# A ViT tower kernel: patch embedding with the weights stationary, and the MLP normalisation split over two engines

**Profiler page.** One profiled execution on the slowest core, in us unless ns is written; L12 is line 12 of the kernel. 1 busy time (PEld: TensorE's weight loads), 2 busy tenths in 40 slices (PEclk: granted clock), 3 DMA queues, 4 the chain that ended last, 5 costly groups with the idle time before them and its releaser, 6 DMA issues. The chain is left out here.

```text
span 3522.5 us, 92289 instructions
## 1 busy us (share of the span) xinstructions
PE 3037.4 (86%) x28678; PEld 2228.2 (63%) x28678; DVE 2154.8 (61%) x5829; ACT 1921.5 (55%) x3776; POOL 1750.5 (50%) x1982
## 2 busy tenths in 40 slices
PE   8969999987999998889999897999998767782685
PEld 8946666665666666656666574666666566672463
DVE  1137777654777775547777563777775598886200
ACT  0027777674677776647777583677766543340221
POOL 0055555265555544555555164455535666671677
PEclk9959999987899999969999896999998888785797
DMA  6633333201333330033333102333330001111233
GB/s 226 219 55 88 87 85 84 64 1 29 82 87 84 84 86 8 1 76 86 86 87 87 36 1 43 84 85 84 84 72 1 2 24 35 36 47 14 48 59 40
DMA packets 222758, 227.60 MB, mean 65 GB/s; under 512 B 54136, under 2 KB 220494, under 8 KB 222542
## 3 DMA queue, kind: packets, MB, share of 16 engines
q1 hardware_dynamic: 210952, 216.20, 25.5%
q0 software_dynamic: 11264, 8.66, 1.8%
q10 hardware_dynamic: 326, 0.15, 0.0%
HBM read 49.98 MB, written 17.51 MB: 19 GB/s over the span
## 5 line engine op out<-in xcount | busy, mean ns | idle before, releaser
L815 DVE TENSOR_REDUCE negmax<-ps 99x4 f32<-99x792 f32 x1024 | 1005.3, 982 | 320.6 <-PE ps L586 314.8
L426 ACT ACTIVATE probs<-ps 99x792 f32<-99x792 f32 x1024 | 847.4, 828 | 327.2 <-PE ps L569 298.1
L569 PE MATMUL ps<-Q,K 49*99 49x198 f32 x4096 | 450.0, 299 | 54.9 <-ACT probs L426 54.8
L602 PE MATMUL ps<-probs,V 99*32 99x198 f32 (+1 forms) x8192 | 468.0, 347 | 3.7 <-ACT probs L426 3.7
L586 PE MATMUL ps<-K,Q 48*99 48x198 f32 x4096 | 385.3, 267 | 26.6 <-DVE negmax L815 18.2
L569 PEld LDWEIGHTS ps<-Q,K 49*99 49x99 f32 x4096 | 264.2, 166 | 221.9 <-ACT probs L426 84.6
L372 POOL CAST hi<-xqk 128x396 fp32r<-128x396 f32 x256 | 131.9, 515 | 534.1 <-ACT xqk L445 518.7
L586 PEld LDWEIGHTS ps<-K,Q 48*99 48x99 f32 x4096 | 275.9, 169 | 42.7 <-DVE negmax L815 30.5
L602 PEld LDWEIGHTS ps<-probs,V 99*32 99x32 f32 (+1 forms) x8192 | 219.7, 112 | 104.2 <-ACT probs L426 4.6
L374 POOL TENSOR_TENSOR lo<-xqk,hi 128x396 fp32r<-128x396 f32 x256 | 265.9, 1039 | 20.5
L673 PE MATMUL ps<-yT,wqkv 128*128 128x396 f32 x512 | 263.7, 599 | 10.5 <-ACT xqk L445 5.8
(11 more groups left out here) (235 smaller groups left out, 5753.4 us busy)
## 6 DMA issues: line engine op xcount, KB each, us to landing
Q<-hi SPq DMA_DIRECT2D x512, 99.0 KB, 3.4
K<-hi SPq DMA_DIRECT2D x512, 99.0 KB, 3.5
xt<-in_x SPq DMA_DIRECT2D x32, 1176.0 KB, 5.3
Q<-lo SPq DMA_DIRECT2D x256, 99.0 KB, 3.5
K<-lo SPq DMA_DIRECT2D x256, 99.0 KB, 3.5
out_dram<-h SPq DMA_DIRECT2D x64, 98.0 KB
table<-r_g SPq DMA_DIRECT2D x64, 98.0 KB
Q<-mT SPq DMA_DIRECT2D x256, 6.2 KB
```

The costliest lines, as they stand in the source:

```text
L426: act.activation(probs[:, 2 * g:2 * g + 2, :], ps[0:R, 0:2, 0:2 * W], ACT.Exp, scale=SCALE).then_inc(probs_ready, 1)
L569: last = pe.matmul(ps[0:R, o, t * W:(t + 1) * W], K[rows, b, c, im * W + t * R:im * W + (t + 1) * R], Q[rows, b, c, im * W:(im + 1) * W], ...
L602: last = pe.matmul(ps[32 * i:32 * i + 32, 4, c * W:(c + 1) * W], V[0:rows_k, bv, im * 2 + tk, hd, :], probs[0:rows_k, im * HEADS + hd, tk ...
L815: dve.tensor_reduce(negmax[:, im, :, :, c].rearrange("p t o -> p o t"), ps[0:R, 2:4, 0:2 * W].rearrange("p o (t c) -> p o t c", t=2), AX.X ...
```

**Starting point.**

| what | value |
|---|---|
| profiled execution | 3524.21 us, span 3522.5 us |
| PE / DVE / ACT / POOL busy in the span | 86% / 61% / 55% / 50% |
| embedding, L132: 1536 instructions | 170.3 us busy, 10.4 us idle before them, on the load of `xt` |
| DMA in the embedding (20 to 100 us) | share 0.69, 233 GB/s |
| MLP of layer 0 (window 700 to 850 us), ACT L512, four a pair | 52.6 us busy, mean 482 ns |
| the same window, POOL: bias L393 / power L386 / eps L382 | mean 1273 / 1018 / 201 ns |
| the same window, DVE: shift L890 | mean 484 ns (0.15 or 0.64 us in the timeline) |
| the same window, DVE idle before L872, on PE | 44.7 us |
| PE busy in 20 us stretches of the MLP stage, layer 0 and layer 3 | 20.00 us each, at granted clock 1.00 |
| the same, layer 1 and layer 2 | 19.06 to 19.75, and 19.08 to 19.57 us, at clock 1.00 |

**Task.**

```python
patches = ...                                   # (64, 196, 768)
tok = patches @ conv_w + conv_b                 # conv_w (768, 128)
h = jnp.concatenate([cls, tok], axis=1) + pos_embed
for i in range(4):
    y = layernorm(h, ln1_w[i], ln1_b[i])
    ...                                         # attention
    h = h + (o @ proj_w[i] + proj_b[i])
    y = layernorm(h, ln2_w[i], ln2_b[i])
    y = jax.nn.gelu(y @ fc1_w[i] + fc1_b[i], approximate=False)   # 128 -> 256
    h = h + (y @ fc2_w[i] + fc2_b[i])                             # 256 -> 128
h = layernorm(h, norm_w, norm_b)
...
```

**Modification.** The diff.

Embedding: `conv_w` blocks become stationary, and the patches of a pair (392 columns) the moving operand, so a pair takes 6 matmuls into a transposed accumulator; ACT copies it to SBUF, PE transposes it in four pieces against the identity, and DVE adds as before. A load brings two pairs instead of one, in three slots. The semaphores of this part are cleared behind it, with a barrier of all engines. MLP: ACT normalises tiles 0 and 1 of a pair, DVE tiles 2 and 3; DVE also adds the bias row, from POOL; the order of DVE's step changes.

```diff
-            acc = pb("acc", [128, 2, 4, D])
+            tokT = sb("tokT", [128, 2, 4 * P1])
+            acc = pb("acc", [128, 2, 512])
+            tok = pb("tok", [128, 2, 4, D])
...
-                def load(pair, slot):
-                    sp.dma_start(xt[:, slot, :, :], A["x"][:, :, bass.ds(pair * (4 * P1), 4 * P1)]
+                def load(g, slot):
+                    sp.dma_start(xt[:, slot, :, :], A["x"][:, :, bass.ds(g * (8 * P1), 8 * P1)]
...
+                for i in range(PAIRS):                      # ACT
+                    act.wait_ge(acc_ready, i + 1)
+                    if i >= 2:
+                        act.wait_ge(tok_ready, i - 1)
+                    act.activation(tokT[:, i % 2, :], acc[:, i % 2, 0:4 * P1], ACT.Copy).then_inc(tokT_ready, 1)
...
+                def embed(i):                               # PE
+                    ...
+                    for c in range(CH):
+                        last = pe.matmul(acc[:, i % 2, 0:4 * P1], wconv[:, c, :], xt[:, i // 2 % NX, c, half * 4 * P1:(half + 1) * 4 * P1],
+                                         start=(c == 0), stop=(c == CH - 1))
+                    last.then_inc(acc_ready, 1)
+                def turn(i):
+                    pe.wait_ge(tokT_ready, i + 1)
+                    if i >= 2:
+                        pe.wait_ge(tok_taken, i - 1)
                     for t in range(4):
-                        for c in range(CH):
-                            last = pe.matmul(acc[0:P1, b, t, :], xt[:, slot, c, t * P1:(t + 1) * P1], wconv[:, c, :],
-                                             start=(c == 0), stop=(c == CH - 1))
+                        last = pe.transpose(tok[0:P1, i % 2, t, :], tokT[:, i % 2, t * P1:(t + 1) * P1], ident[:, :])
                     last.then_inc(tok_ready, 1)
+                for i in range(PAIRS):
+                    embed(i)
+                    if i >= 1:
+                        turn(i - 1)
+                turn(PAIRS - 1)
...
+        nc.clear_and_free_semaphores(spent)
+        nc.all_engine_barrier()
...
-                        for t in range(4):                  # ACT, normed2
+                        for t in range(2):
                             last = act.activation(z[:, b, t, :], ..., ACT.Identity,
                                                   scale=rstd2[:, b, t:t + 1], bias=shift2[:, b, t:t + 1])
-                        last.then_inc(z_ready, 1)
+                        last.then_inc(z_act, 1)
...
+                    def mlp_bias(p):                        # DVE, was POOL
+                        dve.wait_ge(z_act, n + 1)
+                        ...
+                        dve.tensor_tensor(hp, hp, bfc2[...].to_broadcast([R, 4, D]), ALU.add).then_inc(hbias2, 1)
+                    def mlp_norm(p, b):
+                        ...
+                        for t in range(2, 4):
+                            last = dve.tensor_scalar(z[:, b, t, :], h[:, bass.ds(p * 4 + t, 1), :]...,
+                                                     mv2[:, b, t, 0:1], rstd2[:, b, t:t + 1], ALU.subtract, ALU.mult)
+                        last.then_inc(z_dve, 1)
...
                     def step(p, u):
-                        mlp_shift(p + 3, (u + 3) % NZ)
-                        mlp_statistics(p + 5, (u + 5) % NZ)
+                        mlp_aggregate(p + 4, u % NZ)
+                        mlp_norm(p + 3, (u + 3) % NZ)
+                        mlp_statistics(p + 5)
+                        mlp_shift(p + 4, u % NZ)
                         mlp_residual(p, u % 2)
+                        mlp_bias(p + 2)
```

More of the change, by code:

```diff
@@ L65, in build, with sem @@
         with ExitStack() as st:
-            sb, pb, sem = scope_tools(st)
+            sb, pb, _ = scope_tools(st)
+            spent = []
+            def sem(name):
+                spent.append(nc.alloc_semaphore(name=name))
+                return spent[-1]
             NX = 3
-            xt = sb("xt", [128, NX, CH, 4 * P1])
+            GROUPS = PAIRS // 2
+            xt = sb("xt", [128, NX, CH, 8 * P1])
             wconv = sb("wconv", [128, CH, D])
@@ L74, in build @@
             clsrow = sb("clsrow", [1, D])
-            acc = pb("acc", [128, 2, 4, D])
+            tokT = sb("tokT", [128, 2, 4 * P1])
+            acc = pb("acc", [128, 2, 512])
+            tok = pb("tok", [128, 2, 4, D])
             x_in = [sem(f"x_in{i}") for i in range(NX)]
             w_in, consts_in, tok_ready, tok_taken = sem("w_in"), sem("consts_in"), sem("tok_ready"), sem("tok_taken")
+            acc_ready, tokT_ready = sem("acc_ready"), sem("tokT_ready")
             posb_ready, cls_ready, cls_out, ident_zero = sem("posb_ready"), sem("cls_ready"), sem("cls_out"), sem("ident_zero")
@@ L92, in _ @@
                     load(i, i)
[L93 to L98, removed]
+                for i in range(NX, GROUPS):
+                    sp.wait_ge(acc_ready, 2 * (i - NX) + 2)
                     load(i, i % NX)
@@ L118, in _ @@
                 pool.affine_select(out=ident[:, :], in_=ident[:, :], compare_op=ALU.not_equal, fill=1.0,
-                                   base=0, pattern=[[-1, 128]], channel_multiplier=1)
+                                   base=0, pattern=[[-1, 128]], channel_multiplier=1).then_inc(ident_zero, 1)
                 pool.memset(dup[:, :], 0.0).then_inc(dup_zero, 1)
@@ L127, in _ @@
                 pe.wait_ge(w_in, 16)
-                def embed(slot, b):
+                def embed(i):
+                    half = i % 2
+                    if i % 2 == 0:
+                        pe.wait_ge(x_in[i // 2 % NX], 16 * (i // 2 // NX + 1))
+                    if i >= 2:
+                        pe.wait_ge(tokT_ready, i - 1)
+                    for c in range(CH):
[4 more added lines that the diff above has]
+                    pe.wait_ge(tokT_ready, i + 1)
+                    if i >= 2:
+                        pe.wait_ge(tok_taken, i - 1)
                     for t in range(4):
-                        for c in range(CH):
-                            last = pe.matmul(acc[0:P1, b, t, :], xt[:, slot, c, t * P1:(t + 1) * P1], wconv[:, c, :],
-                                             start=(c == 0), stop=(c == CH - 1))
+                        last = pe.transpose(tok[0:P1, i % 2, t, :], tokT[:, i % 2, t * P1:(t + 1) * P1], ident[:, :])
                     last.then_inc(tok_ready, 1)
[L136 to L144, removed]
+                pe.wait_ge(ident_zero, 2)
+                for i in range(PAIRS):
[3 more added lines that the diff above has]
+                turn(PAIRS - 1)
             @block.vector
@@ L159, in _ @@
                             last = dve.tensor_tensor(h[0:P1, bass.ds(q * 8 + (4 * b + 2 * im), 2), :],
-                                                     acc[0:P1, b, 2 * im:2 * im + 2, :], posb[:, :, :], ALU.add)
+                                                     tok[0:P1, b, 2 * im:2 * im + 2, :], posb[:, :, :], ALU.add)
                         last.then_inc(tok_taken, 1)
+        nc.clear_and_free_semaphores(spent)
+        nc.all_engine_barrier()
         with ExitStack() as st:
@@ L238, in build @@
             oT_ps, oT_ready, proj_ps, attn_done = (sem(n) for n in ("oT_ps", "oT_ready", "proj_ps", "attn_done"))
-            ln2_stats, ln2_aggr, ln2_var, ln2_rstd, ln2_shift, z_ready, hbias2 = (sem(n) for n in (
-                "ln2_stats", "ln2_aggr", "ln2_var", "ln2_rstd", "ln2_shift", "z_ready", "hbias2"))
+            ln2_stats, ln2_aggr, ln2_var, ln2_rstd, ln2_shift, z_act, z_dve, hbias2 = (sem(n) for n in (
+                "ln2_stats", "ln2_aggr", "ln2_var", "ln2_rstd", "ln2_shift", "z_act", "z_dve", "hbias2"))
             zT_ps, zT_ready, hid_ps, hid_ready, fc2_ps, mlp_done = (sem(n) for n in (
@@ L383, in factor @@
                         if type(p) is not int or p >= NZ:
-                            pool.wait_ge(z_ready, n - (NZ - 1))
+                            pool.wait_ge(z_act, n - (NZ - 1))
+                            pool.wait_ge(z_dve, n - (NZ - 1))
                         pool.wait_ge(ln2_var, n + 1)
                         pool.tensor_tensor(rstd2[:, b, :], var2[:, :], mhalf[:, :], ALU.pow).then_inc(ln2_rstd, 1)
[L388 to L401, removed]
+                    for p in range(NZ):
+                        factor(p, p)
                     with pool.Fori(0, PAIRS // NZ - 1) as q:
                         for u in range(NZ):
-                            both(q * NZ + (NZ + u), u)
-                    for p in range(PAIRS - 2, PAIRS):
-                        bias(p)
+                            factor(q * NZ + (NZ + u), u)
             RAW = 17 * 16
@@ L714, in transposes @@
                         n = l * PAIRS + p
-                        pe.wait_ge(z_ready, n + 1)
+                        pe.wait_ge(z_act, n + 1)
+                        pe.wait_ge(z_dve, n + 1)
                         if type(p) is not int or p >= 2:
@@ L865, in _ @@
                     slots(dve, l, body)
```

(45 more changed lines are left out.)

**Outcome.** The edit saved 1.4% of the run time.

| | before | after |
|---|---|---|
| median | 3519.32 us (3501.69 to 3528.50, 5 runs) | 3467.99 us (3458.32 to 3485.91, 5 runs) |
| ratio | | 0.9859, 95% interval 0.9828 to 0.9891 |
| profiled execution, span | 3524.21, 3522.5 us | 3485.91, 3484.2 us |

The kernel became 51 us faster, 1.4%. Cut into stages, the two profiled executions differ as follows. A stage ends where DVE copies the last weights of a layer or adds the last residual of a stage; the starts of these instructions are read from the two traces.

What follows compares the result with a forecast made beforehand. Both changed stages were taken to be bound by PE. From 3518 us, a net 17 us in the embedding and 4 us in the MLP stage were taken off, giving 3497 us, range 3468 to 3524.

Steps and rivals of the forecast that it cites:

- The side: Whole kernel: faster by over 1% given 0.27, within 1% 0.64, slower by over 1% 0.09.
- Embedding, forecast 17 us: Embedding: PE 24 us shorter, less 4 us for the first load, 1 for the last pair, 2 for clearing and barrier.
- PE's work: Embedding: 384 instructions at about 130 us plus 128 transposes at 13 us, 143 us in place of 167.
- The start: Embedding: the first load is twice as large and costs 4 us more.
- The copy and turn of the last pair: End of the embedding: the last pair has a copy and a transpose behind it, 1 us more.
- Clearing and the barrier: Behind the embedding: clearing the semaphores and the barrier of all engines cost about 2 us.
- The DMA share: Embedding: 38.5 MB must come in 143 us, a share near 0.8 after 0.69, expected to hold.
- MLP stage, forecast 4 us (9 at most): MLP: PE nearly full, so relieving ACT and POOL fills only gaps, 9 us at most; DVE nearly binds, 4 us counted.
- DVE's load: MLP: DVE's step takes 3.4 us against PE's 3.45 us a pair, so DVE nearly binds.
- the two tiles: MLP, DVE's step: normalising two tiles of a pair takes 0.45 us.
- the wait: MLP, DVE's step: waiting for POOL's factor takes 0.2 us.
- The strongest way to slower: MLP: DVE's in-order step takes 3.9 us a pair through waits, +51 us, giving 3552 us; slower by over 1% 0.09.

Runs made afterwards that it cites:

- The two kernels with the loop at 1141: The kernel before with the bias row moved from POOL to DVE, in front of or behind the shift; the stage behind the layers took 741.4 and 740.3 us.

**Why the prediction was wrong.**

The forecast was 3497 us, 21 us faster, with a range from 3468 to 3524 us; the kernel came out 51 us faster, at 3467.99 us, just outside. The side and the two changed stages were right, and both gave more than they were counted for; 10 us came from a stage that was not counted at all.

**Main cause of the outcome.** Three gains add up, as the two profiled executions show them: 24 us in the embedding, 18.5 us in the four MLP stages (and 3.3 us where the next layer's weights are prepared behind them), and 10 us in a stage that the change does not touch. Each was seen apart. With the new embedding alone the kernel took 3507.25 in place of 3517.11 us, and layer 0's weights were ready at 174.3 in place of 198.2 us. With the new MLP alone it took 3486.67 us, its MLP stages 485.2 in place of 501.3 us, and everything behind the layers 723.2 in place of 733.7 us. The gains sum to 55.8 us, beside 51 us between the medians. The attention stages, which are untouched too, took between 2035 and 2080 us over the profiles of all nine kernels, in no order of the changes made, and blur each single run by that much.

**Embedding, forecast 17 us, measured 23.9 us: right in mechanism, the terms off.** PE's work was to fall from 167 to 143 us; it fell from 170.3 us (10.4 to 180.7) to 143.6 us (12.7 to 156.3). The start was to come 4 us later and came 2.3 us later. The copy and turn of the last pair, counted 1 us, lie within the 143.6 us. Clearing and the barrier were counted 2 us, which no row stood behind, and cost 0.5 us: from PE's last instruction to the weights of layer 0 it took 17.5 us before and 18.0 us after. The DMA share was 0.69 to 0.82 from 20 to 140 us, where near 0.8 was expected, and PE did not wait for it after the first load.

What makes PE's part shorter is more exact than "fewer instructions". An instruction with 392 columns took 0.329 us, 0.84 ns for a column, and one with 128 columns 0.1087 us, 0.85 ns for a column. The old form (patches stationary, weights moving) moved 128 columns against only 98 stationary ones: 24 x 128 = 3072 columns a pair (twice each, as each matmul is two instructions) where the new one moves 2352. But with the same 2352 columns moved in pieces of 98, an instruction took 0.111 us, no less than with 128 columns, and the weights of layer 0 were ready at 219.0 us, worse than before the change. So an fp32 matmul with 128 stationary columns has two floors here, its columns moved and about 0.11 us, and only long moves stay clear of the second. The Trainium skill, "TensorE: Matmul & The Clock Gate", Part 2, says that the spacing of matmuls is set by the weight load and the matmul together and that the load goes by its column count, P / 1.2 ns. By that page the load of 128 columns would take an estimated 107 ns; the 111 ns of these matmuls agree with it, the transposes of the MLP stage do not. They also load 128 stationary columns, for 99 moved ones, and four of them took 0.34 us (763.06 to 763.40 us, before the change), 0.085 us each, which is the time of the moved columns alone. So the second floor is one of these matmuls and not of every instruction that loads 128 columns; that the load is what makes it was not tried apart.

**MLP stage, forecast 4 us (9 at most), measured 18.5 us: this step failed.** The prediction took PE as full where its busy time was 20.00 of 20 us, in two of the four layers, and counted only the idle time shown in the others, as all that less work on ACT and POOL could give back. But a modelled matmul reads as busy while the next one is late. The start-to-start times say it: a round of PE needs 3.45 us when nothing holds it, 106.3 us from the first to the last fc2 product of a layer, and the two layers with "20.00 of 20" took 109.1 us, the two others 111.4 us. That is 2.8 + 5.1 + 5.1 + 2.8 = 15.8 us; the remaining 2.7 us lie in the stage's start, where the first fc2 product came 14.0 to 14.1 us after the attention stage in place of 14.5 to 15.4. What shortened the start was not tried by itself.

What held PE was a chain, not the amount of anyone's work. Behind each fc2 product (the second product of the MLP) came DVE's residual (0.69 us), DVE's shift (the offset of a later pair's normalisation), four tiles on ACT (1.65 us), then PE's transposes, which began 0.13 us after the last tile in the late rounds (tiles done at 766.49, transposes at 766.62 us). In every second round of layer 0 the shift took 0.64 us in place of 0.15: it ended at 764.63 us, just when POOL's bias add ended (764.61). With DVE in place of POOL adding the bias row, in front of the shift, the shift was short again and the chain still too long: the stage took 124.3 us, where it took 124 to 126 us before the change. With the row behind the shift it took 120.7 us, all of the gain, with ACT's work unchanged. With only the tiles split between ACT and DVE (bias on POOL) the tiles' part of the chain is shorter, and the stage took 121.1 to 122.0 us. So either move would have been enough for the rounds, the bias row's only with its place behind the shift; the change makes both, and besides puts the shift in front of the residual. The Trainium skill, "SBUF — State Buffer", section "SBUF: two separate sides", says that DVE and GpSimd share a port pair under an exclusive lock, which a DVE instruction with two inputs in SBUF (as the shift) takes against a GpSimd one that reads SBUF (as the bias row), and that the loser waits until the other is done; the trace agrees with 0.64 against 0.15 us.

**DVE's load: a little less than forecast.** The forecast gave DVE a step of 3.4 us, a wait of 0.2 us in it, against PE's 3.45 us. Measured, a step takes 3.45 us from residual to residual with 0.23 us of waiting for POOL's factor and 0.21 us for the fc2 product in it, so 3.2 us with the first wait: DVE follows PE and does not set the pace. Two of its terms stood on no row: the two tiles, counted 0.45 us, took 0.57 us, and the wait counted 0.2 us took 0.23 us. The strongest way to slower, 3.9 us a pair, did not happen.

**The stage behind the layers, put at nothing in the forecast, 10 us.** Before the change DVE waited 2.8 to 3.0 us at the start of four rounds of its loop, 11.5 us in all, for nothing in the program, while the instruction queue moved 26 packets in 240 us; after the change there is no such wait and 6 packets. The change adds instructions to DVE's program ahead of this loop, most of them in the MLP stage, and so its start moves from instruction 1116 to 1171. Forty semaphore increments put ahead of it in the kernel before, with no other change, took the waits away as well, 726.6 us with their own 4.1 us in it. The Trainium skill, "Runtime: NRT & Kernel Launch", section "Instruction fetch mechanics", says that instructions are fetched in blocks of 256, that an engine other than PE holds two blocks, and that a taken branch to a place outside them stalls until the block is fetched. The loop has 324 instructions from its start to its branch, so it can lie over two blocks or over three; by that page it would stall, as an estimate, for 68 of 256 starting places. Over nine kernels the loop stalled where it began at 1114 to 1141, and not from 1150 to 1173. The two kernels with the loop at 1141 also waited 1.6 us or more between instructions 1148 and 1150. If a block ends there, the loops from 1150 on lie in two blocks and the others in three, which fits all nine; where the blocks lie is read from this wait and from nothing else.

**The preparation of weights, 3.3 us.** It takes 7.7 us in place of 8.7 to 8.9. Before the change the products that start it run slower (four of them 0.98 us in place of 0.58 us). The granted clock in these products was 0.50 before the change (842.8 to 843.9 us) and still 1.00 after it (818.7 to 819.4 us). Why it came down later there was not tried.

**What to carry to other kernels.**

Where PE reads busy for the whole stretch, compare the start-to-start time of its rounds with its best round before calling it full. Look for the chain that leaves PE and returns to it within one round, and put work that nobody waits for (a bias row) behind the part that somebody does. For fp32 matmuls, count the columns moved and, with 128 stationary columns, the floor of about 0.11 us that each instruction showed here; make the operand stationary that fills its 128 columns and move the other in long runs. And look at the stages that were not touched: adding a few instructions ahead of a long loop can take waits at its start away, or bring them.

**What the runs showed of the hardware.**

- A DVE loop of 324 instructions lost 2.8 to 3.0 us in each round but the first when it began at instruction 1114 or 1116 of the program, 4.4 us or more (in two waits) at 1141, and nothing at 1150 to 1173: up to 18 us of a stage of 723 us, with the same work.
- An fp32 matmul instruction with 128 stationary columns took 0.329 us for 392 moved columns and 0.111 us for 98. A transpose with 128 stationary columns took 0.085 us for 99.
- A DVE instruction of 0.15 us took 0.64 us while POOL's bias add ran, and ended 0.02 us behind it.
- An untouched attention stage took from 506 to 521 us over the nine kernels. What differs is how long PE's granted clock stays at 0.50. In the kernel before it was back at 1.00 52 us behind the weights in layer 1, and fell again 4 us before the end of the stage (506.0 us); in layers 2 and 3 it was back after 73 us and fell 21 us before the end (520.5 us each). In the second 40 us behind the weights of the layer its mean was 0.86 in layer 1 and 0.59 in layer 3 (stretches of 40 us, busy times of PE, PEld, DVE, ACT, POOL, then clock):

```profile
888.00:928.00 40.00, 39.30 (x416) 25.53 (x414) 26.92 (x54) 26.51 (x44) 20.86 (x25) 0.86 0.35 89
...
2184.00:2224.00 40.00, 39.83 (x308) 25.65 (x308) 20.51 (x41) 20.33 (x33) 14.94 (x18) 0.59 0.27 65
```

PE was as busy in the one as in the other (39.30 and 39.83 of 40 us) but did 416 instructions against 308, and the stages took 506.0 and 520.5 us. What decides when the clock returns stays open; it was not tried.
